# Decoder layer on one core: context values on column tiles of TensorE, a smaller transposed context, and a later wait for the row of maxima

## The chip, the core and the metric

The kernel runs on one core of a Trainium2 chip. The core has TensorE (PE, with its weight loads listed apart as PEld), VectorE (DVE), ScalarE (ACT), GpSimd (POOL) and SyncE (SP), which starts most transfers. The metric is the device time of one launch in microseconds, as the median of several runs. One more execution is profiled; times of single instructions come from it.

## The reference

A pre-norm decoder layer over 64 sequences ("batches" below) of 256 tokens and 256 features, with 16 heads of 16 features. It has linear attention, cross attention to 77 context rows of 192 features, and a gated feed-forward network with quantized weights and activations.

```python
x = x + _L0_attn_ref(_layernorm(x, axis=-1), Wqkv, Wout, bout)
x = x + _L0_xattn_ref(_layernorm(x, axis=-1), ctx_768, mask, Wq, Wk, Wv, Wo)
x = x + _L0_ffn_ref(_layernorm(x, axis=-1), w_gate, w_up, w_down)

# cross attention, x: (64, 256, 256), context: (64, 77, 192), f32
q = (x @ Wq).reshape(B, N, HEADS, hd).transpose(0, 2, 1, 3)
k = (context @ Wk).reshape(B, M, HEADS, hd).transpose(0, 2, 1, 3)
v = (context @ Wv).reshape(B, M, HEADS, hd).transpose(0, 2, 1, 3)
scores = jnp.where(context_mask[:, None, None, :], einsum('bhid,bhjd->bhij', q, k) * hd ** (-0.5), max_neg)
out = jnp.einsum('bhij,bhjd->bhid', softmax(scores, axis=-1), v)
return out.transpose(0, 2, 1, 3).reshape(B, N, DIM) @ Wo
```

The change touches only `v = context @ Wv` and the storage of the context that feeds it and the keys.

## The kernel before

The kernel has an attention phase, whose last L937 record starts at 1459 us, and a feed-forward phase behind it. The attention phase treats one batch after the other. It is written by hand, one instruction stream for each engine, with semaphores between them; `bodies` runs `body(b, par, h)` for b from -2 to 64, where most of the middle is a hardware loop of two batches. A body handles several batches at different stages: the cross attention of batch b (guard `t_`), the linear attention and the context projections of b+1 (guard `s`), the first projections of b+2, and the third normalisation of b-1.

The context of a batch has 77 rows, padded to JP = 80. The softmax is computed with the context rows on the partitions. The first JA = 64 rows of two neighbouring heads share the 128 partitions; they are called pairs, and their values are in V1. The last JB = 16 rows of eight heads share the 128 partitions as well; these are the small ones, with their values in V2. So the values are wanted in two layouts. Before the change the kernel gets them by repeating columns of the transposed context:

- PE transposes and pads the context with L1099 into bank 3 of ps (PSUM), as two halves k of the 192 features.
- ACT's `context` (L797, L799) copies it into ctxT [128, 2, 256]. The first 128 columns of each half k hold the 64 pair rows twice; the other 128 hold the 16 small rows eight times.
- PE's `context_keys` (L930) multiplies 80 of these columns with Wk, two matmuls for each group of eight heads.
- PE's `context_values(part)` (L937) uses 128 columns of ctxT as weights and all 256 columns of Wv as moving data, two matmuls (k = 0, 1) for each part. Part 0 gives the pair values, in ps bank 2, columns 0 to 255; part 1 gives the small values, in columns 256 to 511. Half, or seven eighths, of each row of the result belongs to heads that the partition doesn't serve, and isn't used.
- ACT's `pair_values` (L788) takes from the first part, for each half of the partitions, the columns of its heads (strided by two heads) into V1. DVE's `small_values` (L627) masks the second part into V2.

The order on PE around these is: scores of the second tile (L901), context keys (L930), the numerator of the linear attention (L1019), pair values (L937), the transposes of mtile (L1029), small values (L937), then `shifted_pairs`. mtile holds the score maxima that DVE reduces at L588. Its transpose goes from ps bank 3 through ACT (L818) into mrow, the row of maxima. `shifted_pairs` computes the scores again, transposed, in three products for each of two groups g (L920, twelve matmuls on 32-row tiles), and adds the negated maxima with a product of AUG1 and mrow (L924, four matmuls). Ahead of `shifted_pairs`, PE waits for a_m (mrow is there) and g_kbd (keys are there). L1029 waits for v_max and for v_kT, since DVE's masked keys kTm (L605) read bank 3, into which L1029 writes. Behind come the transposes of otok (L893), `shifted_rest` (L910, L911) and the output projection of the linear attention (L953), whose second half waits for DVE's low part of oT (L578).

A matmul of f32 operands leaves two records of MATMUL and two of LDWEIGHTS in the trace. In the forms of the trace, 32*128 before an operand's shape stands for the rows and columns of the array that an instruction uses.

Of the kernel before, what the change touches and what calls it, by code (L numbers as in the profile page):

```python
# [16 lines left out]
F32 = mybir.dt.float32  # L17
# [7 lines left out]
ACT = mybir.ActivationFunctionType  # L25
# [3 lines left out]
P = 128  # L29
H = 16  # L30
HG = 8
HD = 16
# [14 lines left out]
JA = 64  # L47
JB = 16
JP = JA + JB
NPAIR = HG // 2  # L50
# [3 lines left out]
def decoder_layer(nc, x, ctx, mask, wqkv, wout, bout, wq, wk, wv, wo, wgate, wup, wdown, out):  # L54
# [17 lines left out]
    with top:  # L72
        def sb_in(stack):
            return lambda name, shape, dt: stack.enter_context(nc.sbuf_tensor(name, shape, dt))

        def sem_in(stack):
            return lambda name: stack.enter_context(nc.semaphore(name))

        keep = sb_in(top)
        ps = top.enter_context(nc.psum_tensor("ps", [P, 8, 512], F32))  # L80
        wh = keep("wh", [P, 3, FT * D], F16)
        wl = keep("wl", [P, 3, FT * D], F16)
        wscale = keep("wscale", [P, 3], F32)
        xmax = keep("xmax", [P, NB], F32)
        ident = keep("ident", [P, P], F32)
        xf = [keep(f"xf{i}", [P, KC, CH], F32) for i in range(2)]
        tsem = sem_in(top)
        ld_xf = [tsem(f"b_ld{i}") for i in range(2)]
        st_x2, st_xn = [tsem(f"st_x2{i}") for i in range(2)], tsem("st_xn")

        attention_phase(nc, ps, wh, wl, wscale, xmax, ident, xf, ld_xf, st_x2, st_xn, x2_d, xn_d, x, ctx, mask, wqkv, wout, bout,
                        wq, wk, wv, wo, wgate, wup, wdown, sb_in, sem_in)
        feed_forward_phases(nc, top, ps, wh, wl, wscale, xmax, ident, xf, ld_xf, st_x2, st_xn, x2_d, xn_d, g_d, z_d, p_d, out, NB, NCH, FT, sb_in, sem_in)


def attention_phase(nc, ps, wh, wl, wscale, xmax, ident, xf, ld_xf, st_x2, st_xn, x2_d, xn_d, x, ctx, mask, wqkv, wout, bout,
                    wq, wk, wv, wo, wgate, wup, wdown, sb_in, sem_in):
    NB, N, D = x.shape
# [7 lines left out]
    with stack:  # L106
        sb, sem = sb_in(stack), sem_in(stack)
# [12 lines left out]
        wk2 = sb("wk2", [P, 2, D], F32)  # L120
        wv2 = sb("wv2", [P, 2, D], F32)
# [47 lines left out]
        oT = [sb(f"oT{i}", [P, KC, N], F16) for i in range(2)]  # L169
        xb = sb("xb", [P, NT, D], F32)  # L170
        x1 = [sb(f"x1_{i}", [P, NT, D], F32) for i in range(2)]
        ctxT = sb("ctxT", [P, 2, 2 * P], F32)
        kTm = sb("kTm", [P, 2, JP], F32)
        kh = sb("kh", [P, 2, JP], F16)
        kl = sb("kl", [P, 2, JP], F16)
# [47 lines left out]
        p_cT, a_cT = sem("p_cT"), sem("a_cT")  # L223
        p_kT, v_kT, g_kbd = sem("p_kT"), sem("v_kT"), sem("g_kbd")
        p_v, a_v1, v_v2, g_one = sem("p_v"), sem("a_v1"), sem("v_v2"), sem("g_one")
# [7 lines left out]
        p_m, a_m = sem("p_m"), sem("a_m")  # L233
# [7 lines left out]
        def ge(eng, s, value):  # L241

            if isinstance(value, int) and value <= 0:
                return
            eng.wait_ge(s, value)
# [14 lines left out]
        def column(what, b):  # L260

            return cols[:, what, b:b + 1] if isinstance(b, int) else cols[:, what, bass.ds(b, 1)]

        def pair_heads(tile, a):

            return tile[JA * a:JA * (a + 1), :, a, 0:HD]
# [5 lines left out]
        def only(b, n):  # L272

            return isinstance(b, int) and b == n
# [473 lines left out]
        def _(act):  # L748
            sc = nc.scalar
# [33 lines left out]
            def pair_values(b, par):  # L783

                act.wait_ge(p_v, b + 1)
                act.wait_ge(v_v2, b + 1)
                for a in range(2):
                    last = sc.activation(pair_heads(V1[par], a),  # L788
                                         ps[JA * a:JA * (a + 1), 2, 0:D].rearrange("p (n a i) -> p n a i", a=2, i=HD)[:, :, a, :],
                                         ACT.Copy, scale=column(VALID1, b)[JA * a:JA * (a + 1)])  # L790
                last.then_inc(a_v1, 1)

            def context(b):
                act.wait_ge(p_cT, b + 1)
                ge(act, p_v, b)
                c2 = ps[:, 3, 0:2 * JP].rearrange("p (k j) -> p k j", k=2)
                sc.activation(ctxT[:, :, 0:P].rearrange("p k (a j) -> p k a j", a=2),  # L797
                              c2[:, :, None, 0:JA].broadcast_to([P, 2, 2, JA]), ACT.Copy)
                sc.activation(ctxT[:, :, P:2 * P].rearrange("p k (h j) -> p k h j", h=HG),  # L799
                              c2[:, :, None, JA:JP].broadcast_to([P, 2, HG, JB]), ACT.Copy).then_inc(a_cT, 1)  # L800

            def keys_and_values(b, t, nth_tile):
                act.wait_ge(p_kv, 2 * b + nth_tile)
# [5 lines left out]
            def body(b, par, h):  # L809
                s, t_ = there(b + 1), there(b)  # L810
                if s:
                    context(b + 1)
                    act.wait_ge(p_q, b + 2)
                    ge(act, p_num, b + 1)
                    sc.activation(qT[:].rearrange("p k n -> p (k n)"), ps[:, 2, :], ACT.Relu, scale=1.0 / (WUP * NUP)).then_inc(a_q, 1)
# [19 lines left out]
                if s:  # L835
                    pair_values(b + 1, 1 - par)
# [31 lines left out]
        def _(pe):  # L868
            te = nc.tensor
# [44 lines left out]
            def shifted_pairs(b, par):  # L914

                for g in range(2):
                    for i, part in PASSES:
                        for j in range(NPAIR):
                            r = slice(32 * j, 32 * j + 32)
                            te.matmul(ps[:, 4 + j, g * N:(g + 1) * N], K1[par][i][r, g].rearrange("p a k -> p (a k)"),  # L920
                                      q2T[part][r, g, :], start=(i == 0 and part == 0), stop=False)
                    for j in range(NPAIR):
                        r = slice(32 * j, 32 * j + 32)
                        last = te.matmul(ps[:, 4 + j, g * N:(g + 1) * N], AUG1[r, g, :], mrow[r, :], start=False, stop=True)  # L924
                last.then_inc(p_sT, 1)

            def context_keys(g):

                for k in range(2):
                    last = te.matmul(ps[:, 3, g * JP:(g + 1) * JP], wk2[:, k, g * P:(g + 1) * P], ctxT[:, k, JA:JA + JP],  # L930
                                     start=(k == 0), stop=(k == 1))
                return last

            def context_values(part):

                for k in range(2):
                    last = te.matmul(ps[:, 2, part * D:(part + 1) * D], ctxT[:, k, part * P:(part + 1) * P],  # L937
                                     wv2[:, k, :], start=(k == 0), stop=(k == 1))
                return last

            def weight(part, n, m):
# [50 lines left out]
            def body(b, par, h):  # L992
# [8 lines left out]
                if s:  # L1001
                    pe.wait_ge(v_bd, b + 2)
                    queries(2, 0, xn1T, v_xl[0], b + 2, p_q)
                    if only(b, -1):
                        pe.wait_ge(v_wa, 2)
                    pe.wait_ge(a_cT, b + 2)
                    context_keys(0)
# [6 lines left out]
                if s:  # L1014
                    context_keys(1).then_inc(p_kT, 1)
                    pe.wait_ge(a_q, b + 2)
                    for t in range(NT):
                        for g in range(2):
                            last = te.matmul(ps[:, t, g * NG:(g + 1) * NG], qT[:, g, t * P:(t + 1) * P], kvbd[:, g, :],  # L1019
                                             start=True, stop=True)  # L1020
                    last.then_inc(p_num, 1)
                    context_values(0)
                if only(b, 0):
                    pe.wait_ge(g_c, 14)
                if t_:
                    pe.wait_ge(v_max, 2 * b + 2)
                    pe.wait_ge(v_kT, upto(b + 2))
                    for t in range(NT):
                        last = te.transpose(ps[:, 3, 0:N // 2].bitcast(BF16)[:, t * P:(t + 1) * P], mtile[:, t, :], identb[:])  # L1029
                    last.then_inc(p_m, 1)  # L1030
                if s:
                    context_values(1).then_inc(p_v, 1)
                if t_:
                    pe.wait_ge(a_m, b + 1)
                    pe.wait_ge(g_kbd, b + 1)
                    shifted_pairs(b, par)
                if s:
# [49 lines left out]
                if there(b + 2):  # L1087
# [3 lines left out]
                    for g in range(2):  # L1091
                        for t in range(NT):
                            last = te.matmul(ps[:, 2, g * (P + 1):(g + 1) * (P + 1)], ktok[:, t, g * P:(g + 1) * P],
                                             vtok[:, t, g, :], start=(t == 0), stop=(t == NT - 1))
# [3 lines left out]
                    for k in range(2):  # L1098
                        last = te.matmul(ps[:, 3, k * JP:(k + 1) * JP], ctxin[par][:, k * P:(k + 1) * P], pick[par][:],  # L1099
                                         start=True, stop=True)  # L1100
# [4 lines left out]
            for n, src in enumerate((first[:], valid[:], some[:, 0:1].broadcast_to([NB, P]), validx[:, 0], validx[:, 1])):  # L1105
                last = te.matmul(ps[:, 7, n * NB:(n + 1) * NB], src, ident[0:NB, 0:NB], start=True, stop=True)
# [3 lines left out]
            pe.wait_ge(v_wa, 1)  # L1110
            pe.wait_ge(a_mk, 2)
            bodies(pe, body)
            transpose_weights(2)

# [726 lines left out]
```

## Time and profile before

| what | value |
|---|---|
| median of 3 runs | 2554.56 us (2554.37 to 2554.63) |
| profiled execution, own time | 2555.39 us |
| profiled execution, span from first to last instruction | 2553.6 us |
| mean granted TensorE clock | 0.991 of full |
| PE busy | 2470.8 us, 97% of the span |
| DVE, ACT, POOL busy | 1985.8, 1232.9, 803.0 us |

How to read it: busy time of PE is a union of records whose ends are modelled, so a stretch can be fully busy and still have room. Start times are measured. A group "x4" in the order of time is four records of one line merged; the second number is the time from the first start to the last end.

### The profile page before, as it was taken

The page shows a single profiled execution, that of the slowest core. Times are in us where ns is not written, and L with a number is a line of the kernel's source. Part 1 is how long each engine was busy: PE and PEld are TensorE (multiplying, and loading weights), DVE is VectorE, ACT ScalarE, POOL GpSimd, SP SyncE. Part 2 cuts the span into 40 slices and gives each one's busy share as a digit, 9 for nine tenths or more (in the row PEclk, how much of TensorE's full clock was granted, in tenths as well). Part 3 has the DMA queues.
Part 4 walks back from the last instruction along what each step waited for, and adds up shares of the span by engine and source line. Part 5 has one row for each costly group of instructions (what it writes and reads, how often), then busy time and mean ns, then how long its engine had stood idle before and what let it go on. Part 6 is the DMA issues. An engine that isn't in the chain of part 4 may idle for free. (4 is left out here: it accounts for less than half of the span.)

```text
span 2553.6 us, 58227 instructions
## 1 busy us (share of the span) xinstructions
PE 2470.8 (97%) x19514; PEld 1777.7 (70%) x19514; DVE 1985.8 (78%) x3601; ACT 1232.9 (48%) x1934; POOL 803.0 (31%) x1339
## 2 busy tenths in 40 slices
PE   4999999999999999999999979999999899989999
PEld 3888888888888888888888844444444344438888
DVE  5777777777777777777777778888999999986665
ACT  2444443444443444443444447776888744443332
POOL 3444434344434344434344402221555500000000
PEclk9999999999999999999999989999999999999999
DMA  3111111111111111111111037775888889999996
GB/s 96 33 35 40 40 36 40 36 35 40 40 36 40 36 35 40 40 36 40 36 35 40 31 107 263 263 264 221 275 290 286 283 310 306 307 319 341 331 332 253
DMA packets 169870, 361.47 MB, mean 142 GB/s; under 512 B 22315, under 2 KB 62827, under 8 KB 169835
## 3 DMA queue, kind: packets, MB, share of 16 engines
q1 hardware_dynamic: 144139, 290.75, 34.2%
q10 hardware_dynamic: 25696, 70.27, 6.9%
q8 instruction: 20, 0.33, 0.0%
q14 instruction: 15, 0.12, 0.0%
HBM read 184.79 MB, written 176.16 MB: 141 GB/s over the span
## 5 line engine op out<-in xcount | busy, mean ns | idle before, releaser
L1737 PE MATMUL ps<-R,wh 128*128 (+1 forms) x2304 | 699.3, 381 | 7.7 <-DVE R L1430 4.2
L1737 PE MATMUL ps<-R,wl 128*128 (+1 forms) x1152 | 438.6, 381 | 0.0
L1737 PEld LDWEIGHTS ps<-R,wh 128*128 128x128 f16 x2304 | 226.1, 98 | 303.5 <-issue 24.3
L1812 PE MATMUL ps<-wh,R 128*128 128x256 f16 x1536 | 253.7, 274 | 3.7 <-DVE R L1592 3.7
L988 PEld LDWEIGHTS ps<-V,expT 128*128 128x128 f32 x2048 | 249.9, 191 | 0.0
L988 PE MATMUL ps<-V,expT 128*128 128x34 f32 x2048 | 249.8, 267 | 0.0
L780 ACT ACTIVATE expT<-ps 128x512 f32<-128x512 f32 x320 | 170.3, 608 | 99.5 <-PE ps L924 99.0
L1812 PE MATMUL ps<-wl,R 128*128 128x256 f16 x768 | 210.3, 274 | 0.0
L1737 PEld LDWEIGHTS ps<-R,wl 128*128 128x128 f16 x1152 | 113.1, 98 | 128.9 <-issue 1.9
L588 DVE TENSOR_REDUCE mtile<-ps 128x16 bf16<-128x1280 f32 x128 | 191.0, 1492 | 11.7 <-PE ps L901 11.7
L355 POOL TENSOR_TENSOR ve<-mv,epst 128x2 f32<-128x2 f32 x192 | 38.4, 200 | 483.9 <-DVE mv L493 483.9
L805 ACT ACTIVATE ktok<-ps 128x256 f32<-128x256 f32 x128 | 49.2, 384 | 273.4 <-PE ps L972 273.4
L1684 ACT ACTIVATE uq<-ps,sc 128x1024 int16<-128x1024 f32 x96 | 106.9, 1114 | 140.7 <-PE ps L1737 131.4
L972 PE MATMUL ps<-wah,xn1T 128*128 128x512 f16 x512 | 153.5, 382 | 21.2 <-DVE xn1T L578 21.2
L1699 ACT ACTIVATE R<-R 128x1024 f16<-128x1024 int16 x96 | 94.4, 1046 | 155.3 <-PE ps L1812 145.1
L1812 PEld LDWEIGHTS ps<-wh,R 128*128 128x128 f16 x1536 | 150.9, 98 | 21.9 <-DVE R L1592 3.7
L364 POOL TENSOR_TENSOR xb<-xin,bias 128x512 f32<-128x512 f32 x64 | 81.3, 1271 | 211.3 <-DVE xn L500 196.5
L1436 DVE TENSOR_REDUCE gtop<-gs 128x1024 f32 x96 | 117.1, 1220 | 31.1 <-ACT gs L1620 31.1
L358 POOL TENSOR_TENSOR rstd<-ve,mhalf 128x2 f32<-128x2 f32 x192 | 134.5, 700 | 17.6 <-POOL ve L355 4.8
L500 DVE TENSOR_SCALAR xn<-x,mv,rstd 128x256 f32<-128x256 f32 x256 | 94.7, 412 | 48.1 <-POOL rstd L358 48.0
L937 PE MATMUL ps<-wv,ctxT 128*128 128x256 f32 x512 | 131.5, 386 | 0.0
L1545 DVE TENSOR_TENSOR gs<-xf,uq 128x1024 f32<-128x1024 int16 x96 | 117.4, 1224 | 17.7 <-ACT uq L1684 16.3
(232 smaller groups left out, 5609.2 us busy)
## 6 DMA issues: line engine op xcount, KB each, us to landing
gate_scratch<-gs ACTq DMA_DIRECT2D x96, 512.0 KB, 3.0
product_scratch<-gs SPq DMA_DIRECT2D x96, 512.0 KB, 4.3
R<-product_scratch SPq DMA_DIRECT2D x96, 512.0 KB, 6.5
gf<-gate_scratch SPq DMA_DIRECT2D x48, 512.0 KB, 4.7
gs<-gate_scratch SPq DMA_DIRECT2D x48, 512.0 KB, 4.6
level_scratch<-gz SPq DMA_DIRECT2D x96, 256.0 KB, 3.1
xf<-level_scratch SPq DMA_DIRECT2D x96, 256.0 KB, 3.5
xin<-in_x SPq DMA_DIRECT2D x64, 256.0 KB, 2.6
```

The costliest lines, as they stand in the source:

```text
L358: pool.tensor_tensor(rstd[i][:], ve[i][:], mhalf[:], ALU.pow).then_inc(g_rs[i], 1)
L500: last = vec.tensor_scalar(dst[:, t, :], src[:, t, :], mv[i][:, t, 0:1], rstd[i][:, t:t + 1], ALU.subtract, ALU.mult)
L588: vec.tensor_reduce(mtile[:, t, :].rearrange("p (j r) -> p j r", j=NPAIR)[:, :, 0:4], ps[:, 4:8, 0:4 * JP].rearrange("p j (r k) -> p j r k ...
L780: sc.activation(expT[:, c, :, :], ps[:, 3 + c, :].rearrange("p (g n) -> p g n", g=2), ACT.Exp, scale=1.0 / (VUP * VUP)).then_inc(a_e, 1)
L937: last = te.matmul(ps[:, 2, part * D:(part + 1) * D], ctxT[:, k, part * P:(part + 1) * P], wv2[:, k, :], start=(k == 0), stop=(k == 1))
L972: last = te.matmul(ps[:, t, :], xn1T[i][:, k, t * P:(t + 1) * P], (wah, wal)[j][:, k * 3 * D + D:(k + 1) * 3 * D], start=(i == 0 and j == ...
L988: last = te.matmul(ps[:, 4 + t, c0:c0 + 2 * (HD + 1)], expT[:, 1 + j, g, t * P:(t + 1) * P], V1[par][:, g * NPAIR + j].rearrange("p a i -> ...
L1436: vec.tensor_reduce(at(gtop, n * NP + j), gs[j][:], AX.XY, ALU.max)
L1545: vec.tensor_tensor(gs[j][:].rearrange("p a c -> p (a c)"), zl[j], uq[j][:], ALU.mult).then_inc(v_p, 1)
L1684: nc.scalar.activation(uq[j][:].rearrange("p (a c) -> p a c", a=2), pair(j), ACT.Copy, scale=sc[:, KU:KU + 1]).then_inc(a_f, 1)
L1737: last = te.matmul(o, lhs[:, w, col:col + P], tokens(n, k, part), start=(k == 0 and q == 0), stop=(k == KC - 1 and q == 2))
L1812: last = te.matmul(o, lhs[par][:, c0:c0 + P], rhs[:, 2, w0:w0 + D], start=(k == 0 and q == 0), stop=(k == FT - 1 and q == 2))
```

## The change

The transposed context ctxT shrinks from 256 to 96 columns in each half: 80 columns with each context row once, and the 16 small rows a second time, so that columns 64 to 95 hold the small rows twice and fill 32 weight columns. Context keys use the first 80 columns.

The pair values are now four matmuls. Each has 64 weight columns (the pair rows) and writes 64 partitions, that is one column tile of the array, and its 128 moving columns are the columns of Wv for the heads of that half alone. ACT reads the result as 128 adjacent columns. The small values are now eight matmuls. Each has 32 weight columns, writes 32 partitions, and moves only the 2 x 32 columns of Wv for the heads that those partitions serve. DVE still masks them.

The wait for a_m moves from the front of `shifted_pairs` to the first matmul that reads mrow.

```diff
-        ctxT = sb("ctxT", [P, 2, 2 * P], F32)
+        ctxT = sb("ctxT", [P, 2, JP + JB], F32)
...
-                                         ps[JA * a:JA * (a + 1), 2, 0:D].rearrange("p (n a i) -> p n a i", a=2, i=HD)[:, :, a, :],
+                                         ps[JA * a:JA * (a + 1), 2, 0:P].rearrange("p (n i) -> p n i", i=HD),
...
-                sc.activation(ctxT[:, :, 0:P].rearrange("p k (a j) -> p k a j", a=2),
-                              c2[:, :, None, 0:JA].broadcast_to([P, 2, 2, JA]), ACT.Copy)
-                sc.activation(ctxT[:, :, P:2 * P].rearrange("p k (h j) -> p k h j", h=HG),
-                              c2[:, :, None, JA:JP].broadcast_to([P, 2, HG, JB]), ACT.Copy).then_inc(a_cT, 1)
+                sc.activation(ctxT[:, :, 0:JP], c2, ACT.Copy)
+                sc.activation(ctxT[:, :, JP:JP + JB], c2[:, :, JA:JP], ACT.Copy).then_inc(a_cT, 1)
...
+                    if g == 0:
+                        pe.wait_ge(a_m, b + 1)
                     for j in range(NPAIR):
                         r = slice(32 * j, 32 * j + 32)
                         last = te.matmul(ps[:, 4 + j, g * N:(g + 1) * N], AUG1[r, g, :], mrow[r, :], start=False, stop=True)
...
-                    last = te.matmul(ps[:, 3, g * JP:(g + 1) * JP], wk2[:, k, g * P:(g + 1) * P], ctxT[:, k, JA:JA + JP],
+                    last = te.matmul(ps[:, 3, g * JP:(g + 1) * JP], wk2[:, k, g * P:(g + 1) * P], ctxT[:, k, 0:JP],
                                      start=(k == 0), stop=(k == 1))
...
-            def context_values(part):
+            def pair_values(a, k):
+
+                te.matmul(ps[JA * a:JA * (a + 1), 2, 0:P], ctxT[:, k, 0:JA],
+                          wv2[:, k, :].rearrange("p (n a i) -> p n a i", a=2, i=HD)[:, :, a, :], start=(k == 0), stop=(k == 1))
+
+            def small_values():
 
                 for k in range(2):
-                    last = te.matmul(ps[:, 2, part * D:(part + 1) * D], ctxT[:, k, part * P:(part + 1) * P],
-                                     wv2[:, k, :], start=(k == 0), stop=(k == 1))
+                    for j in range(NPAIR):
+                        c = slice(32 * j, 32 * j + 32)
+                        last = te.matmul(ps[c, 2, D:2 * D].rearrange("p (g c) -> p g c", g=2)[:, :, c], ctxT[:, k, JA:JP + JB],
+                                         wv2[:, k, :].rearrange("p (g c) -> p g c", g=2)[:, :, c], start=(k == 0), stop=(k == 1))
                 return last
...
-                    context_values(0)
+                    for k in range(2):
+                        for a in range(2):
+                            pair_values(a, k)
...
-                    context_values(1).then_inc(p_v, 1)
+                    small_values().then_inc(p_v, 1)
                 if t_:
-                    pe.wait_ge(a_m, b + 1)
                     pe.wait_ge(g_kbd, b + 1)
                     shifted_pairs(b, par)
```

On PE, from the numerator of the linear attention to the first group of `shifted_pairs`, the program before has these rows (a matmul written once here is one instruction of the program; the shape is that of its result):

```order
L1019 MATMUL ps<-kvbd,qT 128x136 x3
L937 MATMUL ps<-wv,ctxT 128x256 x2
L1029 MATMUL ps<-identb,mtile 128x128 [waits v_kT,v_max,g_c]
L1029 MATMUL ps<-identb,mtile 128x128
L937 MATMUL ps<-wv,ctxT 128x256 x2
L920 MATMUL ps<-q2T,K_0 128x256 [waits g_kbd,a_m]
L920 MATMUL ps<-q2T,K_0 128x256 x7
L920 MATMUL ps<-q2T,K_1 128x256 x4
L924 MATMUL ps<-mrow,AUG 128x256 x4
```

The same stretch of PE's stream after the change, where the lines have moved by a few:

```order
L1026 MATMUL ps<-kvbd,qT 128x136 x3
L936 MATMUL ps<-wv,ctxT 64x128 x4
L1038 MATMUL ps<-identb,mtile 128x128 [waits v_kT,v_max,g_c]
L1038 MATMUL ps<-identb,mtile 128x128
L944 MATMUL ps<-wv,ctxT 32x2x32 x8
L918 MATMUL ps<-q2T,K_0 128x256 [waits g_kbd]
L918 MATMUL ps<-q2T,K_0 128x256 x7
L918 MATMUL ps<-q2T,K_1 128x256 x4
L924 MATMUL ps<-mrow,AUG 128x256 [waits a_m]
L924 MATMUL ps<-mrow,AUG 128x256 x3
```

Four matmuls of 128x256 became four of 64x128 and eight of 32x64, in the same two places, and the wait for a_m now stands twelve matmuls later.

## Rows read from the trace of the kernel before

**Rows 1.** The page: engine totals; and L937's group with busy us and mean ns.

```profile
PE 2470.8 (97%) x19514; PEld 1777.7 (70%) x19514; DVE 1985.8 (78%) x3601; ACT 1232.9 (48%) x1934; POOL 803.0 (31%) x1339
...
L937 PE MATMUL ps<-wv,ctxT 128*128 128x256 f32 x512 | 131.5, 386 | 0.0
```

**Rows 2.** Stage table: length, busy PE, PEld, DVE, ACT, POOL, clock, DMA share, GB/s.

```profile
60.49:1433.00 1372.51, 1365.65 (x13046) 1147.06 (x13047) 1004.04 (x2497) 578.42 (x1280) 560.63 (x1157) 1.00 0.11 37
```

**Rows 3.** PE in order of time, one batch: start us, length us, line, count.

```profile
711.97 0.57 PE L930 MATMUL ps<-ctxT,wk 128*128 128x80 f32 x4
...
713.23 1.13 PE L1019 MATMUL ps<-kvbd,qT 128*128 128x136 f32 x8
714.20 1.03 PE L937 MATMUL ps<-wv,ctxT 128*128 128x256 f32 x4
715.06 0.28 PE L1029 MATMUL ps<-identb,mtile 128*128 128x128 bf16 x2
715.17 1.08 PE L937 MATMUL ps<-wv,ctxT 128*128 128x256 f32 x4
716.19 0.51 PE L920 MATMUL ps<-q2T,K 32*128 32x256 f16 x12
716.53 0.28 PE L924 MATMUL ps<-mrow,AUG 32*128 32x256 bf16 x4
...
716.96 0.28 PE L924 MATMUL ps<-mrow,AUG 32*128 32x256 bf16 x4
717.17 0.66 PE L893 MATMUL ps<-ident,otok 128*128 128x128 f32 x4
...
718.75 0.38 PE L953 MATMUL ps<-wal,oT 128*128 128x256 f16 x2
719.24 0.61 PE L953 MATMUL ps<-wah,oT 128*128 128x256 f16 x4
...
735.74 1.13 PE L1019 MATMUL ps<-kvbd,qT 128*128 128x136 f32 x8
```

**Rows 4.** PE in order of time, narrow windows at changes of array width.

```profile
712.72 0.34 PE L930 MATMUL ps<-ctxT,wk 128*128 128x80 f32 x1
...
712.89 0.39 PE L930 MATMUL ps<-ctxT,wk 128*128 128x80 f32 x2
...
715.88 0.38 PE L937 MATMUL ps<-wv,ctxT 128*128 128x256 f32 x1
...
717.17 0.33 PE L893 MATMUL ps<-ident,otok 128*128 128x128 f32 x1
...
717.33 0.38 PE L893 MATMUL ps<-ident,otok 128*128 128x128 f32 x2
...
717.55 0.27 PE L893 MATMUL ps<-ident,otok 128*128 128x128 f32 x1
```

**Rows 5.** PE in narrow windows inside L930's group.

```profile
713.00 0.39 PE L930 MATMUL ps<-ctxT,wk 128*128 128x80 f32 x2
...
713.12 0.28 PE L930 MATMUL ps<-ctxT,wk 128*128 128x80 f32 x1
```

**Rows 6.** DVE and ACT in order of time, same batch; brackets: idle before, releaser.

```profile
714.25 0.38 DVE L605 TENSOR_SCALAR kTm<-ps,cols 128x160 f32<-128x160 f32 x1
...
715.14 0.76 DVE L619 TENSOR_TENSOR otok<-ps,zz 128x256 f32<-128x256 f32 x2
...
718.49 0.69 DVE L578 SCALAR_TENSOR_TENSOR oT<-ps,oT 128x512 f16<-128x512 f32 x1 [1.59 <-ACT oT L824]
...
710.49 0.38 ACT L797 ACTIVATE ctxT<-ps 128x256 f32<-128x256 f32 x1 [2.01 <-PE ps L1099]
710.77 0.38 ACT L799 ACTIVATE ctxT<-ps 128x256 f32<-128x256 f32 x1
...
715.37 0.38 ACT L818 ACTIVATE mrow<-ps 128x256 bf16<-128x256 bf16 x1 [2.61 <-PE ps L1029]
```

## Prediction

> **What bounds the kernel now.** I read the engines' busy shares first, then the stage table, then TensorE (PE) in order of time through one batch, and last the other engines around the edit. PE is busy 97% of the span and the touched line L937 is a group of 512 records with 131.5 us, eight records for each of the 64 batches [rows 1]. In the stage from 60.49 to 1433 us PE is busy 1365.65 of 1372.51 us, at the full granted clock, while DVE is busy 1004 us and ACT 578 us [rows 2]. The time of a batch is the distance from one L1019 to the next, 713.23 to 735.74 = 22.51 us [rows 3], so what PE gains or loses in a batch counts 64 times, unless a wait takes it back. A busy PE is a modelled figure, so I price by the starts of records. The only large hole on PE in this stretch is at L953: its four records at 719.24 come 0.27 us after the ones at 718.75 can have streamed (two records of 0.11), and they wait for DVE's oT, which ends at 718.49+0.69 = 719.18 [rows 3, 6]. That chain (L924, exponentials and oT on ACT, oT on DVE) starts behind the edited part and moves with it, so the hole stays as large as it is.
>
> **The unit prices.** Each f32 matmul leaves two records. One of 256 columns takes 0.215 us (four records from 714.20 to 715.06) [rows 3], so I put 128 columns at 0.107 and 64 at 0.054. Weights of 128 f32 columns can't be loaded faster than one set in 0.11 us: L930, with only 80 moving columns, still starts a record every 0.11 to 0.12 us (713.00, 713.12) [rows 5]. I scale that by columns: 0.056 for 64, 0.028 for 32. That is an estimate, as no row has a narrower load. The width of the part of the array that is used changes at two kinds of places. From the full array to row tiles: L937's last record starts at 715.88, streams until 716.09, and L920 starts at 716.19, so 0.10 us is lost. mrow was ready at 715.37+0.38 = 715.75, so that hole isn't a wait [rows 3, 4, 6]. From row tiles to the full array: L924 starts at 716.96, streams 0.11, and L893 starts at 717.17, again 0.10. Its first record then takes 0.16 (717.17 to 717.33) where its later ones take 0.11; in L930 the first takes 0.17 (712.72 to 712.89). That excess is a first load that nothing hides [rows 4]. Row tiles do run side by side: L920's twelve records of 256 columns take 0.34 us, four at a time [rows 3, 4].
>
> **Part 1, the pair values (L937 before L1029).** Removed: four records of 0.215 = 0.86 us. Added: four matmuls of 64 weight and 128 moving columns, eight records, on two column tiles in turn. The order is k0a0, k0a1, k1a0, k1a1, and the two records of each matmul need the same tile. If records start in order and different tiles run together, then a matmul's first record runs beside the second one of the matmul before, and eight records take five slots: 5 x 0.107 = 0.54. Eight loads take 8 x 0.056 = 0.45 and hide under that. Around it the array changes width twice (full to 64 columns and back to full for L1029): 0.10 + 0.10, and the first load shows, 0.06. Sum 0.80, a gain of 0.06 us. L1029 may follow at once, since its other condition, kTm on DVE, ends at 714.25+0.38 = 714.63, before the pair values would [rows 6]. The trace has no column tile at all, so the slots are bounded from both sides: below by 4 x 0.107 = 0.43 (all side by side), above by 8 x 0.107 = 0.86 (none). I take 0.54 because the nearest rows, the row tiles, show real overlap and because nothing there lets two records of one tile overlap.
>
> **Part 2, the small values (L937 behind L1029).** Removed: 715.17 to 716.09 = 0.92 us, of which 0.05 is a first record with its load showing. Added: eight matmuls of 32 weight and 64 moving columns, sixteen records on four column tiles. By the same in-order rule that is nine slots of 0.054 = 0.48; the loads are 16 x 0.028 = 0.45. One more change of width (full to 32 columns) costs 0.10 and a first load 0.03; the change to L920's row tiles was there before. Sum 0.61, a gain of 0.31 us. The bounds are 8 x 0.054 = 0.43 and 16 x 0.054 = 0.86.
>
> **Part 3, the wait for mrow.** It moves from the front of L920 to the first L924. Before, mrow is ready 0.69 us after L1029 starts (715.06 to 715.75), and PE needs it 1.13 us after (716.19): no stall to remove [rows 3, 6]. After, PE would reach L920 about 0.11+0.10+0.03+0.48+0.10 = 0.82 us behind L1029's start, so the old place would just do (0.13 to spare), and the first L924 comes 0.34 later. The move is worth nothing by itself; it is insurance if part 2 runs faster than I say. Queued behind the wait on PE are L924, the second L920 group and everything after; none of it is held unless mrow is more than 0.4 us later than now.
>
> **Part 4, the context copies on ACT.** Two activations of 128x256 (0.38 us each) become 128x160 and 128x32. They end at 710.77+0.38 = 711.15 [rows 6], and PE wants them only at 711.97, where L930 begins, 0.8 us later [rows 3]. At most 0.3 us of ACT's idle time is added. The context keys L930 read the same 80 columns. Reading ps for V1 keeps its 64x128 size. All this costs and gives nothing on the path. The cover is the query projection; if it went, the smaller copies would give up to 0.3 us.
>
> **What is late next.** PE comes to L893 (otok) at 717.17 now, and would at about 716.80; otok is ready at 715.14+0.76 = 715.90 [rows 3, 6]. So a gain of 0.37 us passes through.
>
> **Sum.** 0.06 + 0.31 = 0.37 us a batch, 64 batches, 23.7 us. The profiled execution has a span of 2553.6 us and its own time is 2555.39, within 0.9 us of the median of the runs, 2554.56; I subtract from the median: 2530.9 us. Changing the exposed loads to nothing (0.09) gives 2525; that is the lower bound I take.
>
> **Rivals.**
> (1) *Column tiles don't run side by side.* [...] Then the removed and the added streams are equal, 0.86 and 0.86, and the changes of width are pure loss: pair values 0.10+0.06+0.86+0.10 = 1.12 (0.26 more), small values 0.10+0.03+0.86 = 0.99 (0.07 more). That is 0.33 x 64 = 21 us slower, 2576 us. It decides from the point where the streams together take over 1.39 us (1.78 before, less 0.39 for changes and first loads), against 1.72 in a row and 1.02 in my forecast. For it: no row of the trace shows such tiles. Against it: row tiles work as wanted.
> (2) *The next tile's weights aren't loaded early.* A matmul's first load waits until the second record of the one before has started. Then each matmul costs a slot and a load: pair values 3 x 0.163 + 0.214 = 0.70, small values 7 x 0.082 + 0.108 = 0.68. With the changes this is 0.96 and 0.81 against 0.86 and 0.92: nothing is left, 2554 us. For it: in the row-tiled stretch the loads that run ahead are for other rows. Against it: the full array loads under its own stream.
> (3) *No load hides under a stream in a column tile.* Eight times (0.107+0.056) and sixteen times (0.054+0.028) are 1.30 and 1.31 us; with 0.20 and 0.10 for the changes 1.50 and 1.41 against 0.86 and 0.92, 1.13 us a batch and 72 us in all, 2627 us. Against it: L937 has a load for each record and still one in 0.215 us, so loads hide where the rows are shared. The Trainium skill ("TensorE: Matmul & The Clock Gate", section on packing small matmuls) says that a weight load overlaps a running matmul only if its row group differs, which is this rival, as column tiles share all rows. The same section reports a speedup of 2.38 for three column tiles of long one-pass matmuls, which speaks for my forecast; no run here shows either so far.
> (4) *A new wait.* If small values were done in 0.3 us, PE would wait for mrow; with the moved wait even that is covered, and the time stays near the forecast.
>
> **How the numbers follow.** Forecast 0.56; rival 2 with half-way cases between it and the forecast 0.17; rival 1 0.16; rival 3 0.08; something better than 2525 0.03. The range from 2524 to 2576 leaves out rival 3 and the last. A measurement here can tell about 0.2%, 5 us. Faster: the forecast, the better case and a few hundredths of the half-way ones, 0.63. Within 0.2%: 0.12. Slower: rivals 1 and 3 and a hundredth, 0.25.
>
> **What would show it.** Right: the distance between L1019 groups falls to 22.14 us; the first pair record starts 0.10 us behind L1019's last stream; L1029 comes 0.80 us after that stream; small values run 0.48 us in steps of 0.054; L920 begins without waiting for mrow, as does L924; the hole before L953 stays. Wrong: eight pair records spread over 0.86 us (rival 1), a step of 0.16 for every second record (rival 2) or for each (rival 3), changes of width that cost other than 0.10, or a PE wait for kTm or mrow.

## The result, and the profile after

The changed kernel takes 2513.02 us (median of 4 runs, 2510.78 to 2515.53) against 2554.47 us before (2553.91 to 2554.63). The ratio is 0.9838 with a 95% interval from 0.9823 to 0.9854. The forecast was 2530.9 us, 23.7 us less than before; measured are 41.4 us less, outside the stated range of 2524 to 2576. The direction was right and the size was not.

The page of the changed kernel, and PE's groups that replace L937's 131.5 us of [rows 1]. After the bar stand the busy us and the mean ns of one:

```profile
PE 2424.7 (97%) x20538; PEld 1734.6 (69%) x20538; DVE 1984.2 (79%) x3601; ACT 1214.6 (48%) x1934; POOL 801.7 (32%) x1339
...
L936 PE MATMUL ps<-wv,ctxT 128*64 128x128 f32 x512 | 42.1, 285 | 0.0
L944 PE MATMUL ps<-wv,ctxT 128*32 128x64 f32 x1024 | 27.6, 225 | 0.0
```

PE is still busy 97% of a shorter span, so that share tells nothing of the gain. The two groups together hold 69.7 us where L937 held 131.5.

PE in order of time through one batch (start us, length us), which answers to [rows 3]:

```profile
713.82 1.13 PE L1026 MATMUL ps<-kvbd,qT 128*128 128x136 f32 x8
714.88 0.66 PE L936 MATMUL ps<-wv,ctxT 128*64 128x128 f32 x8
715.47 0.29 PE L1038 MATMUL ps<-identb,mtile 128*128 128x128 bf16 x2
715.69 0.43 PE L944 MATMUL ps<-wv,ctxT 128*32 128x64 f32 x16
716.05 0.51 PE L918 MATMUL ps<-q2T,K 32*128 32x256 f16 x12
716.39 0.28 PE L924 MATMUL ps<-mrow,AUG 32*128 32x256 bf16 x4
...
718.62 0.38 PE L960 MATMUL ps<-wal,oT 128*128 128x256 f16 x2
719.10 0.61 PE L960 MATMUL ps<-wah,oT 128*128 128x256 f16 x4
...
735.60 1.13 PE L1026 MATMUL ps<-kvbd,qT 128*128 128x136 f32 x8
```

The batch takes 735.60 - 713.82 = 21.78 us where it took 22.51, so 0.73 us less. From the numerator to the first K1 products it is 716.05 - 713.82 = 2.23 us where it was 716.19 - 713.23 = 2.96, again 0.73: the whole gain lies there. The hole ahead of the second half of L960 is the same as before the change (718.62 to 719.10, of which two records of 0.11 fill 0.22, so 0.26).

The other engines in the same batch, which answer to [rows 6]:

```profile
714.84 0.38 DVE L605 TENSOR_SCALAR kTm<-ps,cols 128x160 f32<-128x160 f32 x1
...
715.79 0.38 ACT L816 ACTIVATE mrow<-ps 128x256 bf16<-128x256 bf16 x1 [2.44 <-PE ps L1038]
```

mrow is ready at 716.17, and L924 reads it at 716.39. The K1 products start at 716.05, ahead of it. Before the change mrow was 0.44 us ahead of them.

How the last numerator stands to the end of the span tells what the rest of the kernel did. The first row is of before, whose span is 2553.6 us:

```profile
1456.47 1.13 PE L1019 MATMUL ps<-kvbd,qT 128*128 128x136 f32 x8
```

and this one of after, with a span of 2511.3 us:

```profile
1412.79 1.13 PE L1026 MATMUL ps<-kvbd,qT 128*128 128x136 f32 x8
```

The attention phase is 43.7 us shorter up to here. The part behind it has 1097.1 us before and 1098.5 after. In the profiled executions of the experiments below, where that part is the same program, it has between 1094 and 1099 us. So it scatters by some microseconds by itself.

The 43.7 us are not 64 times 0.73, which would be 46.7. Of the 63 distances of two numerators 59 are shorter by 0.73 us each, 43.1 us in all; nearly all of them are 22.51 us before and 21.78 after. The first one lies anywhere from 20.1 to 21.6 us in the traces of this study. But the third and the last two have about 22.8, 22.6 and 22.8 us in both traces. There PE waits for DVE's oT, and the wait takes the whole gain back. The last of these waits, before and then after:

```profile
1439.97 0.61 PE L953 MATMUL ps<-wah,oT 128*128 128x256 f16 x4 [0.39 <-DVE oT L578]
...
1396.29 0.61 PE L960 MATMUL ps<-wah,oT 128*128 128x256 f16 x4 [1.19 <-DVE oT L578]
```

In the other two the wait grows from 0.20 to 0.93 us and from 0.40 to 1.12. A count by 64 batches, as in the prediction and in the expectations below, is therefore some 7 per cent too high (64 against 59 or 60).

### The profile page after: what moved, and what is told of

It reads as the page before. It is cut to its first block and busy times, and to the rows that moved or that the text cites. A ratio compares the mean times of both kernels' runs of the same rounds, so it can differ in the third digit from the quotient of the medians.

```text
span 2511.3 us, 60211 instructions
## 1 busy us (share of the span) xinstructions
PE 2424.7 (97%) x20538; PEld 1734.6 (69%) x20538; DVE 1984.2 (79%) x3601; ACT 1214.6 (48%) x1934; POOL 801.7 (32%) x1339
## 5 line engine op out<-in xcount | busy, mean ns | idle before, releaser
L1402 POOL TENSOR_TENSOR R<-xf,R 128x1024 f32 x30 | 64.0, 2132 | 196.0 <-ACT R L1621 196.0
```

## The experiments

Each kernel is the changed one with one edit, unless it says otherwise. Differences are against the kernel before, measured on the same chip (medians 2555.99, 2556.08 and 2555.34 us). The distance of two numerators ("the batch") is from each one's trace.

**1. The pair values alone.** The small values are computed as before, from 128 columns that hold the small rows eight times.

```diff
-                    for j in range(NPAIR):
-                        c = slice(32 * j, 32 * j + 32)
-                        last = te.matmul(ps[c, 2, D:2 * D].rearrange("p (g c) -> p g c", g=2)[:, :, c], ctxT[:, k, JA:JP + JB],
-                                         wv2[:, k, :].rearrange("p (g c) -> p g c", g=2)[:, :, c], start=(k == 0), stop=(k == 1))
+                    last = te.matmul(ps[:, 2, D:2 * D], ctxT[:, k, JP:JP + P], wv2[:, k, :], start=(k == 0), stop=(k == 1))
...
```

> The changed kernel with the small values computed as before (128 weight columns, 256 moving columns), so of the new matmuls only the pair values remain. Read from the two traces: from the start of the numerator to the start of the transposes of mtile the batch went from 1.83 to 1.65 us with the pair values on two column tiles. Theory (the two parts add up): 0.18 us a batch, 11.5 us, 2543 us. Rival (the small values alone bring all, the pair values are paid back by the two changes of width): 2554 us.

Measured: 2544.85 us, ratio 0.9955 (0.9938 to 0.9971). That is 11.1 us less, against the theory's 11.5; 1.000 lies outside the interval. The batch is 22.34 us, 0.17 less than before.

**2. The small values alone.** The pair values are computed as before, from a repeated copy of the 64 pair columns.

```diff
-                        for a in range(2):
-                            pair_values(a, k)
+                        te.matmul(ps[:, 2, 0:D], ctxT[:, k, JP + JB:JP + JB + P], wv2[:, k, :], start=(k == 0), stop=(k == 1))
...
```

> The changed kernel with the pair values computed as before (128 weight columns, 256 moving columns), so only the small values are on column tiles. From the start of the transposes of mtile to the start of the first K1 products the traces show 1.13 us before and 0.58 after. Theory: 0.55 us a batch, 35 us, 2519 us. If the parts only work together: less than 25 us.

Measured: 2519.80 us, ratio 0.9855 (0.9839 to 0.9872). The batch is 21.95 us, 0.56 less than before. With 0.17 from the first experiment the parts add up to the 0.73 of both together. More than three quarters of the gain come from the small values, with the wait for mrow in its new place in both kernels; experiment 3 shows what that place contributes.

**3. The wait back in its old place.**

```diff
-                    if g == 0:
-                        pe.wait_ge(a_m, b + 1)
...
+                    pe.wait_ge(a_m, b + 1)
                     pe.wait_ge(g_kbd, b + 1)
                     shifted_pairs(b, par)
```

> The changed kernel with the wait for the row of maxima back in front of the K1 products. In the trace of the changed kernel mrow is ready at 715.79+0.38 = 716.17 us and the K1 products start at 716.05. Theory (the wait has become the bound that its new place avoids): K1 starts about 0.06 us behind 716.17, 0.18 us later, 11 us in all, 2524 us. The prediction on record said that the move is worth nothing: 2513 us.

Measured: 2524.08 us, ratio 0.9876 (0.9859 to 0.9892), some 10 us slower than the changed kernel. Its trace, PE first and ACT behind:

```profile
700.90 0.29 PE L1036 MATMUL ps<-identb,mtile 128*128 128x128 bf16 x2
701.11 0.43 PE L942 MATMUL ps<-wv,ctxT 128*32 128x64 f32 x16
701.66 0.51 PE L918 MATMUL ps<-q2T,K 32*128 32x256 f16 x12
...
701.22 0.39 ACT L816 ACTIVATE mrow<-ps 128x256 bf16<-128x256 bf16 x1 [2.44 <-PE ps L1036]
```

From L942 to L918 it takes 0.55 us instead of 0.36, and L918 starts 0.05 us after mrow ends at 701.61. The wait is the bound here. The new place of the wait is worth 0.18 us a batch, a quarter of all that the change gains.

**4. The wait moved in the kernel before.** This is the kernel before with only the wait moved.

```diff
+                    if g == 0:
+                        pe.wait_ge(a_m, b + 1)
...
-                    pe.wait_ge(a_m, b + 1)
                     pe.wait_ge(g_kbd, b + 1)
```

> The kernel before with only the wait moved behind the first twelve K1 products. Before, mrow is ready 0.43 us ahead of the K1 products. Expected by every theory: no change, 2554.5 us. A gain here would mean that the hole of 0.10 us ahead of K1 was that wait and not the change of width.

Measured: 2554.64 us, ratio 0.9994 (0.9985 to 1.0004), and the batch is 22.51 us, as before. So the same move is worth nothing by itself and 10 us behind faster small values. The hole of 0.10 us ahead of the K1 products was therefore not this wait. That it belongs to the change of width is argued from its place here; experiment 8 tests it.

**5. The new matmuls in the order of tiles.**

```diff
-                    for k in range(2):
-                        for a in range(2):
+                    for a in range(2):
+                        for k in range(2):
                             pair_values(a, k)
...
-                for k in range(2):
-                    for j in range(NPAIR):
+                for j in range(NPAIR):
+                    for k in range(2):
```

> The changed kernel with its new matmuls written tile after tile: for the pair values half 0 with both k, then half 1; for the small values tile 0 with both k, then tile 1 and so on. Theory A (each column tile takes its own work as soon as it is free, whatever the order): four rounds each as now, no change, 2513 us. Theory B (matmuls start in program order, and only the two records inside one f32 matmul are free of it): the pair values take 6 rounds instead of 4 (0.21 us more) and the small values 10 instead of 4 (0.32 us more), 0.53 us a batch, 34 us, 2547 us. Theory C of the prediction (records start in order) is already contradicted by the trace of the changed kernel, which shows 4 and 4 rounds instead of 5 and 9.

Measured: 2514.23 us, ratio 0.9835 (0.9818 to 0.9851): unchanged, theory A. PE in the order of time, then a narrow window at the start of the small values, which catches every record that has started by 695.99:

```profile
695.13 0.67 PE L936 MATMUL ps<-wv,ctxT 128*64 128x128 f32 x8
695.73 0.29 PE L1038 MATMUL ps<-identb,mtile 128*128 128x128 bf16 x2
695.95 0.45 PE L944 MATMUL ps<-wv,ctxT 128*32 128x64 f32 x16
696.33 0.51 PE L918 MATMUL ps<-q2T,K 32*128 32x256 f16 x12
...
695.95 0.28 PE L944 MATMUL ps<-wv,ctxT 128*32 128x64 f32 x4
```

In program order the first four records all belong to tile 0. Four have started within 0.04 us, less than the 0.056 us that a single stream takes, so they are on different tiles. The small values last 0.38 us to the next line, against 0.36 in the alternating order. The pair values last 0.60 instead of 0.59, and the batch is 21.81 us instead of 21.78, so this order costs 0.03 us a batch, where theory B asked for 0.53. Why it costs even that was not looked into.

**6. The same for row tiles.** The K1 products of f16, three for each of four row tiles.

```diff
-                    for i, part in PASSES:
-                        for j in range(NPAIR):
+                    for j in range(NPAIR):
+                        for i, part in PASSES:
```

> The changed kernel with the K1 products (32-row tiles, f16, one record each) written tile after tile, three products on tile 0, then three on tile 1 and so on. Theory A: unchanged, three rounds of 0.11 us in each group, 2513 us. Theory B: 9 rounds instead of 3, 0.64 us more in each of two groups, 1.28 us a batch, 82 us, 2595 us.

Measured: 2511.57 us, ratio 0.9823 (0.9807 to 0.9840). Theory A again; theory B's 82 us are absent, and the batch is 21.80 us. Twelve records still take 0.33 us, and eight have started after the first 0.15:

```profile
695.22 0.53 PE L918 MATMUL ps<-q2T,K 32*128 32x256 f16 x12
695.55 0.30 PE L924 MATMUL ps<-mrow,AUG 32*128 32x256 bf16 x4
...
695.22 0.42 PE L918 MATMUL ps<-q2T,K 32*128 32x256 f16 x8
```

**7. The pair values on four tiles of 32 columns.** The loop runs over q from 0 to 3 instead of a from 0 to 1.

```diff
-                te.matmul(ps[JA * a:JA * (a + 1), 2, 0:P], ctxT[:, k, 0:JA],
+                a = q // 2
+                te.matmul(ps[32 * q:32 * q + 32, 2, 0:P], ctxT[:, k, 32 * (q % 2):32 * (q % 2) + 32],
...
```

> The changed kernel with the pair values on four column tiles of 32 instead of two of 64: eight matmuls of 32 weight and 128 moving columns. The streams stay at four rounds of 0.107 us; the first load that shows shrinks from 0.05 to 0.03 us. If tiles run side by side by their own width: 0 to 0.03 us a batch less, 2511 to 2513 us. If sixteen narrow loads cost more than eight wider ones: up to 0.2 us a batch more, 2526 us.

Measured: 2511.46 us, ratio 0.9819 (0.9803 to 0.9836), with a batch of 21.77 us. The time itself can't be told from the changed kernel's; the batch is 0.01 to 0.02 us shorter, about what a first load of half the columns would save.

**8. One width of array throughout.** As in 7, and the two transposes of mtile are split over the four column tiles too.

```diff
-                        last = te.transpose(ps[:, 3, 0:N // 2].bitcast(BF16)[:, t * P:(t + 1) * P], mtile[:, t, :], identb[:])
+                        for q in range(4):
+                            last = te.transpose(ps[32 * q:32 * q + 32, 3, 0:N // 2].bitcast(BF16)[:, t * P:(t + 1) * P],
+                                                mtile[:, t, 32 * q:32 * q + 32], identb[:])
```

> As the run before it, and the two transposes of mtile are also done on column tiles of 32 (eight instructions), so that the array keeps one width from the pair values through the transposes to the small values. Theory (a change of width costs 0.10 us and a first load): two changes fewer, 0.20 us and 0.05 us of loads, 0.25 us a batch, 16 us, 2497 us; no new wait, since kTm is there 0.2 us ahead of the transposes and mrow is read 0.3 us later than it would be ready. Rival (bf16 transposes don't run side by side on column tiles, 8 x 0.054 us instead of 0.11): 0.3 us more, 2517 us.

Measured: 2497.88 us, ratio 0.9771 (0.9754 to 0.9788). This is the fastest kernel of the study, 13.6 us below experiment 7 on the same chip. The batch is 21.55 us, 0.22 less than in experiment 7. Its trace:

```profile
685.60 1.13 PE L1027 MATMUL ps<-kvbd,qT 128*128 128x136 f32 x8
686.67 0.64 PE L937 MATMUL ps<-wv,ctxT 128*32 128x128 f32 x16
687.15 0.30 PE L1040 MATMUL ps<-identb,mtile 128*32 128x128 bf16 x8
687.26 0.41 PE L945 MATMUL ps<-wv,ctxT 128*32 128x64 f32 x16
687.60 0.51 PE L918 MATMUL ps<-q2T,K 32*128 32x256 f16 x12
687.94 0.28 PE L924 MATMUL ps<-mrow,AUG 32*128 32x256 bf16 x4
...
687.49 0.38 ACT L816 ACTIVATE mrow<-ps 128x256 bf16<-128x256 bf16 x1 [2.35 <-PE ps L1040]
```

The transposes and their surroundings take 0.11 us (687.15 to 687.26) where L1038 took 0.22, and the pair values end without a change: 0.48 to the next line instead of 0.59. That is the two changes of width, 0.10 each, and a first load: where the width stays, the hole is gone. mrow is ready at 687.87 and read at 687.94, where 0.3 us to spare had been expected. In experiment 3 PE started 0.05 us after mrow, so only about 0.02 us is left until that wait becomes the bound.

**9. The pair values on one tile.** Both halves go to partitions 0 to 63, one half after the other. ScalarE reads them there.

```diff
...
-                te.matmul(ps[JA * a:JA * (a + 1), 2, 0:P], ctxT[:, k, 0:JA],
+                te.matmul(ps[0:JA, 2, P * a:P * (a + 1)], ctxT[:, k, 0:JA],
...
```

> The changed kernel with the pair values of both halves sent to the same column tile, one half after the other (both write partitions 0 to 63, side by side in columns); ScalarE moves the second half to the upper partitions of V1 as it copies. The number and size of the records are unchanged. Theory (the gain of the pair values is that two tiles run at once): eight rounds of 0.107 us instead of four, 0.43 us a batch, 27 us more than the changed kernel, 2540 us; that is also rival 1 of the prediction for this part, made real. If the narrower weights alone bring the gain: 2513 us.

Measured: 2534.36 us, ratio 0.9916 (0.9899 to 0.9932), some 20 us slower than the changed kernel, where 27 had been expected. Its trace:

```profile
703.64 1.13 PE L1026 MATMUL ps<-kvbd,qT 128*128 128x136 f32 x8
704.70 1.09 PE L936 MATMUL ps<-wv,ctxT 128*64 128x128 f32 x8
705.72 0.29 PE L1038 MATMUL ps<-identb,mtile 128*128 128x128 bf16 x2
...
1437.65 1.13 PE L1026 MATMUL ps<-kvbd,qT 128*128 128x136 f32 x8
```

The pair values last 1.02 us to the next line instead of 0.59, so 0.43 more, exactly the price expected for a batch. The last numerator comes 24.9 us later than in the changed kernel, which is 0.43 in some 58 batches and not in 64. The profiled execution as a whole shows only 20.4 more, because the part behind has 1094 us there, at the short end of its scatter. All of the pair values' gain is two tiles working at once; the order of the halves, changed here too, cost 0.01 us in experiment 5. Narrower weights on one tile are a loss: the batch is 22.21 us here against 21.95 with the pair values as before (experiment 2).

## Why the prediction was wrong in size

**What held.** PE bounds the batch in nearly all of the attention phase, and what it gains passes through 1:1: 0.73 us in the edited stretch, 0.73 in the batch. The hole ahead of the oT part stayed there; in three batches it grew by the whole gain, which the factor of 64 in the sum left out. A change of width costs the forecast 0.10 us: L1026's last record starts at 714.67, streams 0.11, and L936 starts at 714.88. Here are narrow windows of the changed kernel; each catches all records of a line that run at that moment:

```profile
714.67 0.28 PE L1026 MATMUL ps<-kvbd,qT 128*128 128x136 f32 x1
714.88 0.33 PE L936 MATMUL ps<-wv,ctxT 128*64 128x128 f32 x2
...
714.88 0.44 PE L936 MATMUL ps<-wv,ctxT 128*64 128x128 f32 x4
...
715.04 0.50 PE L936 MATMUL ps<-wv,ctxT 128*64 128x128 f32 x6
...
715.15 0.39 PE L936 MATMUL ps<-wv,ctxT 128*64 128x128 f32 x4
...
715.69 0.26 PE L944 MATMUL ps<-wv,ctxT 128*32 128x64 f32 x4
...
715.69 0.32 PE L944 MATMUL ps<-wv,ctxT 128*32 128x64 f32 x8
...
715.69 0.38 PE L944 MATMUL ps<-wv,ctxT 128*32 128x64 f32 x12
...
715.69 0.43 PE L944 MATMUL ps<-wv,ctxT 128*32 128x64 f32 x16
```

The unit prices held as well. The small values' rounds follow each other by 0.06 us (0.32, 0.38, 0.43; forecast 0.054). The pair values' first four records need 0.11 more than the first two. Their rounds start at 714.88, 715.04 and 715.15, the first step with its load and the next with the stream alone. The exposed loads fit the estimate by columns: from L936 at 714.88 to L1038 it is 0.59 = 4 x 0.11 + 0.05 + 0.10.

**What failed, part 2 and less so part 1: the number of rounds.** The prediction took it that records start in order, and that the two records of one f32 matmul therefore hold up the tiles behind them: five rounds for the pair values and nine for the small values. The windows show rounds of two records for the pair values and of four for the small values (four, eight, twelve, sixteen): four rounds each. The second tile's first record starts together with the first tile's, ahead of a record that stands before it in the program. By parts the forecast was 0.06 and 0.31 us a batch; experiments 1 and 2 measured 0.17 and 0.56. One round less of 0.11 and five less of 0.054 are 0.38 us a batch, and 0.37 + 0.38 = 0.75 against 0.73 measured. Experiments 5 and 6 show that this is general to the orders tried here: a tile that is still busy doesn't hold up the others, even where all its work stands ahead of theirs in the program. Experiment 9 is the opposite case and shows that the rounds do count as soon as the work is on one tile.

**A bound was wrong too.** The prediction gave 8 x 0.054 = 0.43 us as the least that the small values could take with all tiles side by side. Sixteen records on four tiles are four rounds, 0.22 us. The range didn't use these bounds at all: its lower end is the forecast with the exposed loads at nothing. With the prediction's own bounds, 0.43 for each part, it would have reached down by 0.11 + 0.05 us a batch, to about 2521. With 0.22 for the small values it would have reached down by 0.11 + 0.26, to about 2507, and would have held the time. The row-tiled K1 products of the trace before, twelve records in three rounds, could not decide it: each of their matmuls leaves one record and they alternate over the tiles, so starting in order gives three rounds as well.

**Part 3, the wait.** "Worth nothing by itself" is right for the kernel before (experiment 4), and "insurance if part 2 runs faster" names the case that came. But the price in that case, 0.18 us a batch, was in no sum, since the forecast had 0.13 us to spare in the old place. The old place was to come 0.82 us behind the transposes' start; it comes 0.58 behind it (715.47 to 716.05), while mrow needs 0.70 (to 716.17) and 0.05 more pass until PE starts.

**Part 4, the context copies.** As forecast no wait for them shows; ACT's busy time fell from 1232.9 to 1214.6 us, and its share of the span is still 48%. Their effect alone wasn't tried.

**The rivals.** Rival 1 (no tiles side by side) did not happen; experiment 9 made it real for the pair values and found its price right. Rival 2 (the next tile's weights come late) would show a step of 0.16 us at every second record; only the first step is 0.16 (714.88 to 715.04), and the next is 0.11. Rival 3 (no load hides) is refuted by the same rows: in the changed kernel the eight loads of L936 stretch over 0.42 us, under streams that run at the full rate.

```profile
714.88 0.42 PEld L936 LDWEIGHTS ps<-wv,ctxT 128*64 128x64 f32 x8
```

The Trainium skill ("TensorE: Matmul & The Clock Gate", section on packing small matmuls) has the rule that a load overlaps only for another row group; here the rows are the same and the loads overlap, so the measurement decides. The same section says that matmuls start strictly in program order, which is what the failed step assumed of the records; experiment 5 shows the contrary for column tiles and experiment 6 for row tiles. The page "TensorEngine Tiling (Array Packing)", section on key properties, says that tiles run loads and matmuls independently and that a change of tiling mode drains the engine; the traces agree with the first by experiment 5, and with the second by the holes of 0.10 us, which experiment 8 removed together with the changes. Rival 4 did happen: the small values took 0.36 us, the wait would have held PE in its old place, and the new place covered it.

## What to carry to other kernels

Count rounds by the fullest tile, not by program order: in every run here, work of equal size over n tiles took as many rounds as one tile had records, plus 0.10 us and one visible first load where the width of the tiles changed. So put work of one width together, and give neighbours that could go either way the same width: splitting even the two transposes between the column-tiled groups gained another 13.6 us (experiment 8 against 7). When a stage in front of a wait gets shorter, price that wait by its spare time for the best case of the stage as well, because a move that is worth nothing today can be worth a quarter of the gain tomorrow. And before a gain of a batch is multiplied by all batches, look at the first and the last ones: three of them had another bound and gave nothing.

## What the runs showed of the hardware that was not expected

- Tiles of the array worked out of program order among each other. With all of a tile's work written ahead of the next one's, four column tiles had all started within 0.04 us, and three 256-column products on each of four row tiles took 0.33 us as before. Only the two f32 records of each matmul and runs of up to four records on a tile were tried; how long such a run may be before it blocks stays open.
- bf16 transposes ran side by side on four column tiles: eight of them took 0.11 us, as long as the two full ones (715.06 to 715.17 before).
- Sixteen f32 loads of 32 columns and their streams of 64 columns kept up with each other: a record started every 0.014 us on average (0.36 us less 0.10 and a first load of 0.03, over sixteen).
